# Loading the attention bias in three line ranges with a semaphore each

## The chip, the cores and the metric

The kernel runs on the 8 cores of one Trainium2 chip. Each core works on one image of a batch of eight, with its own copy of all weights, and no core waits for another. The metric is the time of one execution on the device, in microseconds, of the slowest of the eight cores. TensorE (PE), VectorE (DVE), ScalarE (ACT) and GpSimd (POOL) compute. The program issues its DMAs from SP's queue and from ACT's queue.

## What is computed

A MetaFormer block: LayerNorm over channels, attention with a relative position bias, a residual, LayerNorm over tokens, a two-layer feed-forward net with sign-binarized weights and a quantization by the absolute maximum, a second residual. What matters here is the attention, with 8 heads of width 48 over 32 x 32 = 1024 tokens, and its bias:

```python
rel = coords[:, None, :] - coords[None, :, :]          # 32 x 32 positions
hidden = jax.nn.gelu(rel / denom @ mlp_w1 + mlp_b1, approximate=False)
bias = transpose(hidden @ mlp_w2 + mlp_b2, (2, 0, 1))  # (heads, 1024, 1024)
...
attn = jnp.einsum('bhnd,bhmd->bhnm', q * scale, k) + bias
attn = jax.nn.softmax(attn, axis=-1)
out = jnp.einsum('bhnm,bhmd->bhnd', attn, v)
```

The bias of a query and a key depends only on the two differences of their positions, so per head there is one table of 64 x 64 values, from which the whole matrix is read with shifts.

## The kernel before, in words

**The bias.** At the start the table is computed (`hid`, `table_chunk`, `table_out`), written to DRAM (`tab`, SP L452), and read back shifted: `load_bias` (L405) issues one DMA per `r`, and `bias[r*32 + x, slot, head, :]` receives `tab` from `r*64 + x` on, `ROW` = 3808 values. That is 59 lines of 64 and half a line more (the constant `PITCH` is 64). One such DMA moves 32 partitions x 2 heads x 3808 values of 4 bytes = 974,848 bytes (952 KB), and four of them (`RT` = 4) fill one slot: 3.90 MB for a pair of heads. `bias` has two slots. Pairs 0 and 2 use slot 0, pairs 1 and 3 use slot 1.

**Units.** A unit is a pair of heads and a half of the queries: unit u is pair u // 2, half f = u % 2. In each unit DVE takes eight row maxima (`row_max`, L1092, called m{u}.0 to m{u}.7 in the orders), which read scores and bias, and eight score tiles get their bias added (s{u}.0 to s{u}.7): six by DVE (`add_bias`, L1099), two by POOL (L583). Then ACT takes exponentials (L905) and PE multiplies by the values (L721). Which lines of a slot a unit reads follows from `score_bias` and `max_bias`: a first unit (f = 0) reads lines 16 to 59, a second (f = 1) reads lines 0 to 43.

**Orders.** The work of PE, DVE, ACT and POOL in the middle of the kernel stands in four lists written out by hand (`PE_ORDER`, `DVE_ORDER`, `ACT_ORDER`, `POOL_ORDER`). PE's results go through three PSUM buffers in turn (`ring`); a buffer is free again when its reader is done. DVE's list around unit 4 is: qk1.3 (L1069), m3.7, m4.0, m4.1, s2.5, m4.2. PE's there is: m3.7 s2.4 m4.0 pv2.2 ct3 m4.1 m4.2 s2.5.

**Who loads the bias, and behind what.** After the table is in DRAM (semaphore `tab_out`), SP issues the loads r = 0, 1 of pair 0, then all four of pair 1, then four small loads. ACT issues the loads r = 2, 3 of pair 0 (L992, L993): it stands there, between the squares of the first LayerNorm (L859) and the scaled weights (L984), waits for `tab_out` itself, and issues the two. Behind L984 come the square roots (L863) on ACT, and on DVE the lift of the weights (L1219) and the reciprocals (L1055), which PE spreads (L628). For pairs 2 and 3, `next_bias(p)` (L463) on SP waits until both units of pair p - 2 have added their bias, that is, until the slot is free, and then issues four loads. SP's later order is: swap_heads(1), swap_heads(2), next_bias(2), swap_heads(3), load_weights(0) (the feed-forward weights W1), next_bias(3), load_weights(1), load_weights(2).

**Who waits.** One semaphore per pair, `bias_in[p]`, counts 64 when all four loads are in. DVE waits for it ahead of the first maximum of a pair (L1089), POOL ahead of each of its adds (L581).

**After unit 3's adds** POOL folds W1's rows (L559), DVE sums what POOL folded (`row_sums`, L1130), and PE, ACT and DVE go on from there to the end of the attention, the feed-forward layers (L788, L816) and the output.

Of the kernel before, what the change touches and what calls it, by code (L numbers as in the profile page):

```python
# [25 lines left out]
B, C, HT, WD = 8, 384, 32, 32  # L26
# [5 lines left out]
PAIRS = HEADS // 2  # L32
SEAT = P // 2
NT = N // P
RT = P // WD
# [14 lines left out]
PITCH = 2 * HT  # L50
PTS = 2 * HT * PITCH
ROW = (HT + NT * RT - RT - 1) * PITCH + WD
TCH = PTS // HALF
TDY = HALF // PITCH

# [135 lines left out]
def program(nc, sbuf, sem, es, x_v, out_v, tab, qkv_w, qkv_b, proj_w, proj_b, mlp_w1, mlp_b1, mlp_w2, mlp_b2,  # L191
# [7 lines left out]
    xn = sbuf("xn", [P, 2, KC, N], F16)  # L199
    bias = sbuf("bias", [P, 2, 2, ROW])  # L200
    room = sbuf("room", [P, 7680])
# [25 lines left out]
    def f16(flat, cols):  # L227
# [10 lines left out]
          for n in cols]  # L238
# [12 lines left out]
    hid = [(made[0:MH, c * CH:(c + 1) * CH] if c < HID else v_flat[0:MH, (c - HID) * CH:(c - HID + 1) * CH])  # L251
           .rearrange("p (a n) -> p a n", a=2) for c in range(TCH)]
    pre = [qk_flat[0:MH, c * CH:(c + 1) * CH].rearrange("p (a y x) -> p a y x", a=2, x=PITCH) for c in range(TCH)]
    tab_s = zp_flat[:, 4 * N:4 * N + 2 * HALF].rearrange("p (r n) -> p r n", r=2)
# [46 lines left out]
    S = {n: sem("s_" + n) for n in names}  # L301
    x_in = [sem(f"x_in{k}") for k in range(KC)]
    pre_ready = [sem(f"pre_ready{i}") for i in range(2)]
    raw_in = [sem(f"raw_in{i}") for i in range(2)]
    bias_in = [sem(f"bias_in{p}") for p in range(PAIRS)]
    swap_in = [sem(f"swap_in{p}") for p in range(PAIRS)]
    max_in = [sem(f"max_in{i}") for i in range(2)]

# [14 lines left out]
    def read(eng, tile):  # L323

        slot, c = PLACE[tile]
        eng.wait_ge(free[slot], c + 2)
# [8 lines left out]
    def unit(u):  # L335
        return u // 2, u % 2
# [45 lines left out]
    def pre_chunk(eng, ops, c):  # L382
# [2 lines left out]
        ops.tensor_tensor(pre[c], at_y[:, :, c * TDY:(c + 1) * TDY].unsqueeze(3).to_broadcast(whole),  # L385
                          at_x.unsqueeze(2).to_broadcast(whole), ALU.add).then_inc(pre_ready[c % 2], 1)

    def probs(u, j):

        return zp[:, (u * NT + j) % Z, :, :]  # L390
# [11 lines left out]
    block = es.enter_context(nc.Block())  # L402


    def load_bias(eng, p, parts):  # L405

        for r in parts:
            src = bass.AP(tab.tensor, tab.offset + 2 * p * PTS + r * PITCH, [[1, WD], [PTS, 2], [1, ROW]])
            eng.dma_start(bias[r * WD:(r + 1) * WD, p % 2, :, :], src).then_inc(bias_in[p], 16)

    @block.sync
    def _(sp):

        def load_weights(i):
            if i < 2:
                if i == 1:
                    sp.wait_ge(S["signs"], FK)
                else:

                    for step in (("qk", 1, 3), ("v", NT // 2 - 1)):  # L420
                        read(sp, step)

                sp.wait_ge(max_in[1], 32 * (2 + i))
                sp.dma_start(raw[i], (W1, W2)[i].rearrange("(k p) n -> p k n", p=P)).then_inc(raw_in[i], 16)
                return
            sp.wait_ge(S["wp_pads"], 1)
            for hh in range(2):
                sp.dma_start(wp[SEAT * hh:SEAT * hh + D, :, :],
                             proj_w.rearrange("(p t d) n -> t d p n", t=2, d=D)[hh]).then_inc(S["wp_in"], 16)

        with nc.allow_non_contiguous_dma(reason="biases by partition"):
            for k in range(2):
                sp.dma_start(w1c[:, k, :], mlp_w1[k].rearrange("(a p) -> p a", a=2)).then_inc(S["mlp_in"], 16)
            sp.dma_start(b1c, mlp_b1.rearrange("(a p) -> p a", a=2)).then_inc(S["mlp_in"], 16)
            for k in range(KC):
                sp.dma_start(t[:, k, :], x_v[:, k, :]).then_inc(x_in[k], 16)
            sp.wait_ge(S["pads"], 2)
            sp.dma_start(w2p[:, :, 0:HEADS], mlp_w2.rearrange("(a p) n -> p a n", a=2)).then_inc(S["mlp2_in"], 16)
            for c in range(RT):
                sp.dma_start(b2c[c * 32:c * 32 + HEADS, :], mlp_b2.rearrange("(p a) -> p a", a=1))\  # L440
                    .then_inc(S["mlp2_in"], 16)
            sp.dma_start(wtmp, qkv_w.rearrange("(k p) n -> p k n", p=P)).then_inc(S["wqkv_in"], 16)
            sp.wait_ge(S["qkb_pads"], 1)
            for hh in range(2):
                at = qkv_b[hh * D:hh * D + 1]
                sp.dma_start(qkb_in[SEAT * hh:SEAT * hh + D, :],
                             bass.AP(at.tensor, at.offset, [[1, D], [2 * D, 2 * PAIRS]])).then_inc(S["qkb_in_s"], 16)
            sp.dma_start(bv, qkv_b[2 * C:3 * C].rearrange("(a n) -> a n", a=1).to_broadcast([P, C]))\
                .then_inc(S["bv_in"], 16)
            sp.wait_ge(S["tab_ready"], 2)  # L450
            for c in range(RT):
                sp.dma_start(tab.rearrange("h (r c n) -> c h r n", r=2, c=RT)[c], tab_s[c * 32:c * 32 + HEADS, :, :])\  # L452
                    .then_inc(S["tab_out"], 16)
            sp.wait_ge(S["tab_out"], 16 * RT)
            load_bias(sp, 0, range(RT // 2))
            load_bias(sp, 1, range(RT))
        with nc.allow_non_contiguous_dma(reason="biases by partition"):
            sp.dma_start(pb[:, :], proj_b.rearrange("(k p) -> p k", p=P)).then_inc(S["late_in"], 16)
            sp.dma_start(b1s[:, :], b1.rearrange("(k p) -> p k", p=P)).then_inc(S["late_in"], 16)
            sp.dma_start(b2s[:, :], b2.rearrange("(k p) -> p k", p=P)).then_inc(S["late_in"], 16)  # L460
            sp.dma_start(flag[:, :], live_in.to_broadcast([P, 1])).then_inc(S["flag_in"], 16)

        def next_bias(p):  # L463

            u = 2 * p - 3
            for j in range(NT):
                if (u, j) not in POOLED:
                    read(sp, ("s", u, j))
            sp.wait_ge(S["pool_added"], sum(at <= (u, NT - 1) for at in POOLED))
            load_bias(sp, p, range(RT))  # L470

        def swap_heads(p):

            sp.wait_ge(S["qh_ready"], 2 * (p + 1))
            for hh in range(2):
                to, a = seat(1 - hh), seat(hh)
                sp.dma_start(swapped[p][to, 0:N], qk[a, p, QH, :]).then_inc(swap_in[p], 16)
                sp.dma_start(swapped[p][to, N:], qk[a, p, KH, half(1)]).then_inc(swap_in[p], 16)

        swap_heads(1)  # L480
        swap_heads(2)
        next_bias(2)
        swap_heads(3)
        load_weights(0)
        next_bias(3)
        load_weights(1)
        load_weights(2)
        for i, n in enumerate(OWN_OUTS):
            m, f = OUTS[n]
            sp.wait_ge(S["out_ready"], i + 1)  # L490
            sp.dma_start(out_v[:, m, half(f)], t[:, m, half(f)]).then_inc(S["out_done"], 16)
        sp.wait_ge(S["out_done"], 16 * 2 * KC)
# [3 lines left out]
    def _(pool):  # L496
# [8 lines left out]
        n = 0  # L505
# [20 lines left out]
        for hh in range(2):  # L526
            shape(qkb_cs[:, PAIRS:], -D - SEAT * hh, [[0, PAIRS]], 1, CS)
        for c in range(1, TCH, 2):
            pre_chunk(pool, nc.gpsimd, c)

        for s, (k, a) in enumerate(PARTS):
# [4 lines left out]
            src, high, rest = weight_views(k, a)  # L536
            nc.gpsimd.tensor_tensor(rest, src, high, ALU.subtract).then_inc(S["wl_ready"], 1)

        pool.wait_ge(S["tab_made"], TCH)
        nc.gpsimd.memset(v[:, :, :, D:], 1.0).then_inc(S["ones"], 1)  # L540
# [37 lines left out]

        def add_bias(u, j):
            read(pool, ("s", u, j))  # L580
            pool.wait_ge(bias_in[u // 2], 16 * RT)  # L581
            scores = lines(probs(u, j))
            nc.gpsimd.tensor_tensor(scores, scores, score_bias(u, j), ALU.add).then_inc(S["pool_added"], 1)  # L583

# [7 lines left out]
        for i, n in enumerate(SHARED_OUTS):  # L592
            m, f = OUTS[n]
# [6 lines left out]
    def _(pe):  # L600
# [226 lines left out]
        pe.wait_ge(S["mlp2_in"], 16 * (RT + 1))  # L827
        for c in range(TCH):
            table_chunk(c)
# [23 lines left out]
    def _(act):  # L853
# [131 lines left out]

        for c in range(TCH):
            act.wait_ge(pre_ready[c % 2], c // 2 + 1)
            nc.scalar.activation(hid[c], pre[c].rearrange("p a y x -> p a (y x)"), ACT.Gelu).then_inc(S["hid_ready"], 1)
        for f in range(2):
            for k in range(KC):  # L990
                square(0, f, k)
        act.wait_ge(S["tab_out"], 16 * RT)  # L992
        load_bias(act, 0, range(RT // 2, RT))  # L993
        act.wait_ge(S["wqkv_in"], 16)
        high_weights(PARTS[0:KC])
        for f in range(2):
# [20 lines left out]
        for n in SHARED_OUTS:  # L1017
            m, f = OUTS[n]
            nc.scalar.activation(y2[:, m, half(f)], y2[:, m, half(f)], ACT.Copy, scale=sc[:, 1:2]).then_inc(S["scaled"], 1)
        for i, n in enumerate(SHARED_OUTS):  # L1020
            m, f = OUTS[n]
# [5 lines left out]
    def _(dve):  # L1027
# [57 lines left out]
        def row_max(u, n):  # L1085
            p, f = unit(u)
            i, hh = divmod(n, 2)
            if f == 0 and n == 0:
                dve.wait_ge(bias_in[p], 16 * RT)  # L1089
            buf, done = filled(dve, ("m", u, n))  # L1090
            to = hh * HT2 + HT2 - 1 - i
            nc.vector.tensor_tensor_reduce(out=image(buf[:, :]), in0=image(buf[:, :]), in1=max_bias(u, hh, i), scale=1.0,  # L1092
                                           scalar=-3.0e38, op0=ALU.add, op1=ALU.max,
                                           accum_out=cm[:, u % 2, to:to + 1]).then_inc(done, 1)
# [186 lines left out]
        for step, n in FINISH:  # L1281
            m, f = OUTS[n]
# [39 lines left out]
```

## Time and profile before

| | us |
|---|---|
| median of 3 runs | 360.32 (358.94 to 361.5) |
| the profiled execution | 359.84 |
| its span on core 3, the slowest | 357.7 |
| spans of the other cores | 352.6 to 356.9 |
| PE busy on core 3 | 308.8 (86%) |
| DVE busy | 274.7 (77%) |
| ACT busy | 195.4 (55%) |
| POOL busy | 105.0 (29%) |

The span goes from the first to the last instruction of a core; the time of the execution has 2.14 us around it. The page of the profile is that of core 3, and the trace can be asked for every core. Busy time of PE is no measure of the work done: the same matmul is busy for about twice as long while the granted clock is at 0.5. Releasers are inferred: "<-DMA x" says that the wait ended when that transfer landed.

### The profile page before, as it was taken

The numbers are of one execution on the slowest core, as the hardware profiler recorded it, in microseconds if no ns is written. First come the engines' busy times: TensorE is split into PE (matmuls) and PEld (weight loads), VectorE is DVE, ScalarE is ACT, GpSimd is POOL, SyncE is SP. The second block draws the span as 40 slices with busy tenths as digits, with TensorE's granted clock in tenths as the row PEclk, the third lists the DMA queues.
The fourth block names the chain that finished last, engine by engine and source line by source line (L and its number), as shares of the span: only waits on it lengthen the run. The fifth ranks groups of instructions, "written<-read, shape, count | busy, mean of one in ns | idle before, by whom it ended". The sixth has DMA issues, their size and how long they took to land.

```text
span 357.7 us, 4579 instructions; the slowest of 8 cores (352.6 to 357.7 us)
## 1 busy us (share of the span) xinstructions
PE 308.8 (86%) x1720; PEld 126.2 (35%) x1720; DVE 274.7 (77%) x405; ACT 195.4 (55%) x254; POOL 105.0 (29%) x96
## 2 busy tenths in 40 slices
PE   0758878999999997999799998789999999999960
PEld 0326323442332331232122332134355554544450
DVE  6997686679788777988979789654828776589957
ACT  3755420063555473667768777886552565597030
POOL 6806520022022022188702888165002010000001
PEclk9986986899999999999799999999989999999995
DMA  5929999001002796808943700000000000000004
GB/s 161 235 59 230 235 201 167 2 0 44 3 0 45 154 203 128 266 1 155 199 84 110 223 2 1 2 0 2 0 0 2 0 2 0 1 3 0 0 2 176
DMA packets 12902, 27.69 MB, mean 77 GB/s; under 512 B 7056, under 2 KB 9488, under 8 KB 11856
## 3 DMA queue, kind: packets, MB, share of 16 engines
q1 hardware_dynamic: 10432, 25.14, 30.1%
q10 hardware_dynamic: 2448, 2.26, 2.9%
q8 instruction: 14, 0.23, 0.3%
q14 instruction: 8, 0.07, 0.1%
HBM read 24.47 MB, written 1.70 MB: 73 GB/s over the span
## 4 chain that ended last, share of the span: by engine, by line
PE 57%; DVE 14%; ACT 9%; DMA 7%; issue 5%; POOL 4%; ACTq 2%; SPq 1%; DVEq 0%; POOLq 0%
PE acc L721 10%; PE ring L816 9%; PE ring L788 9%; PE ring L704 7%; PE ring L649 6%; DMA bias<-tab 6%; PE ring L768 5%; PE ring L669 5%; POOL xn L559 3%; ACT xn L943 3%; PE ring L687 3%; ACT zp L905 2%; DVE qk L385 2%; DVE ring L1092 2%; DVE prod L1132 1%
## 5 line engine op out<-in xcount | busy, mean ns | idle before, releaser
L1092 DVE CUSTOM_DVE_ANT_1 ring<-ring,bias 128x1024 f32<-128x1024 f32 x64 | 77.6, 1239 | 9.1 <-PE ring L687 6.5
L905 ACT ACTIVATE zp<-zp 128x1024 f32<-128x1024 f32 x64 | 66.1, 1050 | 22.6 <-issue 10.3
L721 PE MATMUL acc<-zp,v 128*64 128x512 f32 x256 | 69.9, 629 | 3.6 <-ACT zp L905 3.6
L583 POOL TENSOR_TENSOR zp<-zp,bias 128x1024 f32<-128x1024 f32 x16 | 37.8, 2364 | 107.9 <-ACT zp L898 107.9
L1099 DVE TENSOR_TENSOR zp<-ring,bias 128x1024 f32<-128x1024 f32 x48 | 57.9, 1220 | 10.1 <-PE ring L704 9.1
L704 PE MATMUL ring<-qk 64*128 64x512 f16 x384 | 50.8, 382 | 1.0 <-DVE qk L1069 0.4
L649 PE MATMUL ring<-xn,room 128*128 128x512 f16 x144 | 33.5, 380 | 1.5 <-DVE xn L376 1.1
L687 PE MATMUL ring<-qk 64*128 64x512 f16 x96 | 26.9, 400 | 8.1 <-DVE cm L1092 3.4
L788 PE MATMUL ring<-xn,room 128*128 128x512 f16 x144 | 31.7, 379 | 0.0
L704 PEld LDWEIGHTS ring<-qk 64*128 64x128 f16 x384 | 15.9, 95 | 37.5 <-issue 13.4
L898 ACT ACTIVATE zp<-ring 128x1024 f32<-128x1024 f32 x16 | 16.4, 1023 | 17.3 <-PE ring L704 15.7
L966 ACT ACTIVATE bias<-ring,b1s 128x512 f32<-128x512 f32 (+1 forms) x25 | 16.5, 670 | 14.6 <-PE ring L788 14.6
L721 PEld LDWEIGHTS acc<-zp,v 128*64 128x64 f32 x256 | 13.2, 137 | 27.0 <-issue 17.7
L816 PE MATMUL ring<-qk,room 128*128 128x512 f16 (+1 forms) x120 | 20.9, 336 | 0.0
L1165 DVE TENSOR_REDUCE am<-bias 128x1 f32<-128x512 f32 (+1 forms) x25 | 15.7, 657 | 5.9 <-ACT bias L966 5.9
L1069 DVE SCALAR_TENSOR_TENSOR qk<-ring,qkb,qk 128x1024 f16<-128x1024 f32 x8 | 10.3, 1284 | 12.8 <-ACT qk L880 12.8
L788 PEld LDWEIGHTS ring<-xn,room 128*128 128x128 f16 x144 | 14.1, 98 | 16.9 <-issue 0.6
L649 PEld LDWEIGHTS ring<-xn,room 128*128 128x128 f16 x144 | 13.1, 98 | 19.6 <-issue 1.8
L687 PEld LDWEIGHTS ring<-qk 64*128 64x128 f16 x96 | 5.9, 94 | 38.2 <-issue 16.7
L576 POOL TENSOR_TENSOR xo<-quot,xo 128x512 f16<-128x512 f32 x8 | 9.3, 1159 | 34.3 <-ACT xo L922 34.3
L880 ACT ACTIVATE qk<-ring,qkb 128x1024 f16<-128x1024 f32 x8 | 8.9, 1116 | 17.5 <-PE ring L649 17.5
L595 POOL TENSOR_TENSOR t<-t,xo 128x512 f32<-128x512 f32 x1 | 1.5, 1494 | 57.6 <-DVE xo L1292 57.6
(151 smaller groups left out, 457.9 us busy)
## 6 DMA issues: line engine op xcount, KB each, us to landing
bias<-tab SPq DMA_DIRECT2D x14, 952.0 KB, 17.7
room<-L_ffn_W SPq DMA_DIRECT2D x2, 2304.0 KB, 10.4
bias<-tab ACTq DMA_DIRECT2D x2, 952.0 KB, 14.6
room<-L_conv_qkv_w SPq DMA_DIRECT2D x1, 1728.0 KB, 10.3
t<-x SPq DMA_DIRECT2D x3, 512.0 KB, 6.4
out<-t SPq DMA_DIRECT2D x5, 256.0 KB, 2.2
qk<-L_conv_proj_w SPq DMA_DIRECT2D x2, 288.0 KB, 4.4
xo<-qk SPq DMA_DIRECT2D x4, 128.0 KB, 2.3
```

The lines of the kernel that those rows point to most:

```text
L583: nc.gpsimd.tensor_tensor(scores, scores, score_bias(u, j), ALU.add).then_inc(S["pool_added"], 1)
L649: last = nc.tensor.matmul(buf[:, half(f)], w[:, k, at:at + P], xn[:, x_s, k, half(f)], start=n == 0, stop=n == len(terms) - 1)
L669: last = nc.tensor.matmul(buf[:, e * HALF:e * HALF + C], xn[:, s, k, at:at + P], w[:, k, QKC:WC], start=n == 0, stop=n == len(terms) - 1)
L687: last = nc.tensor.matmul(buf[:, half(e)], queries, keys, start=True, stop=True)
L704: last = nc.tensor.matmul(buf[:, half(hh)], qk[seat(hh), p, keys, j * P:(j + 1) * P], qk[seat(hh), p, queries, half(1 - f)], start=n == 0, ...
L721: last = nc.tensor.matmul(acc[SEAT * hh:SEAT * (hh + 1), f, :], v[:, j, 2 * p + hh, :], zp[:, (u * NT + j) % Z, hh, :], start=first, stop= ...
L768: last = nc.tensor.matmul(buf[:, 0:HALF], w[:, p, m * P:(m + 1) * P], xo_parts[:, p, f, part, :], start=p == pairs[0] and n == 0, stop=p = ...
L788: last = nc.tensor.matmul(buf[:, 0:HALF], w1t[:, k, o * P:(o + 1) * P], xn[:, s, k, half(f)], start=s == 0 and k == 0, stop=s == 1 and k = ...
L816: last = nc.tensor.matmul(buf, w2t[:, k, m * P:(m + 1) * P], src, start=k == 0 and s == 0, stop=k == FK - 1 and s == 1)
L905: nc.scalar.activation(probs(u, j), probs(u, j), ACT.Exp, scale=SCALE).then_inc(S["p_ready"], 1)
L1092: nc.vector.tensor_tensor_reduce(out=image(buf[:, :]), in0=image(buf[:, :]), in1=max_bias(u, hh, i), scale=1.0, scalar=-3.0e38, op0=ALU.ad ...
L1099: nc.vector.tensor_tensor(lines(probs(u, j)), image(buf[:, :], 2), score_bias(u, j), ALU.add)\
```

## The change

`load_bias` gets a range of values, `first` to `end`, and the semaphore to count, and always issues all four `r`. A slot is cut at `LOW` = 1024 (line 16) and `TOP` = 2816 (line 44). Three semaphores per pair, `bias_in`, `bias_top`, `bias_low`, count the ranges. Pairs 0 and 1 load `LOW` to `ROW` first and 0 to `LOW` behind it, all from SP; ACT loads no bias any more and no longer waits for `tab_out`. Pairs 2 and 3 load `TOP` to `ROW` as soon as the first unit of the pair before in the slot has added its bias (`next_top`), then, when the second has, `LOW` to `TOP` and 0 to `LOW`. DVE now waits ahead of the first maximum of every unit: for `bias_in` (and `bias_top`, from pair 2 on) in a first unit, for `bias_low` in a second. The four orders are the same.

```diff
+LOW, TOP = (HT // 2 * PITCH, (HT + HT // 2 - RT) * PITCH)
...
-    bias_in = [sem(f"bias_in{p}") for p in range(PAIRS)]
+    bias_in, bias_top, bias_low = ([sem(f"bias_{n}{p}") for p in range(PAIRS)] for n in ("in", "top", "low"))
...
+    def bias_there(eng, u):
+        p, f = unit(u)
+        if f == 1:
+            eng.wait_ge(bias_low[p], 16 * RT)
+            return
+        eng.wait_ge(bias_in[p], 16 * RT)
+        if p > 1:
+            eng.wait_ge(bias_top[p], 16 * RT)
...
-    def load_bias(eng, p, parts):
-        for r in parts:
-            src = bass.AP(tab.tensor, tab.offset + 2 * p * PTS + r * PITCH, [[1, WD], [PTS, 2], [1, ROW]])
-            eng.dma_start(bias[r * WD:(r + 1) * WD, p % 2, :, :], src).then_inc(bias_in[p], 16)
+    def load_bias(eng, p, first, end, done):
+        for r in range(RT):
+            src = bass.AP(tab.tensor, tab.offset + 2 * p * PTS + r * PITCH + first, [[1, WD], [PTS, 2], [1, end - first]])
+            eng.dma_start(bias[r * WD:(r + 1) * WD, p % 2, :, first:end], src).then_inc(done, 16)
...
-            load_bias(sp, 0, range(RT // 2))
-            load_bias(sp, 1, range(RT))
+            load_bias(sp, 0, LOW, ROW, bias_in[0])
+            load_bias(sp, 0, 0, LOW, bias_low[0])
+            load_bias(sp, 1, LOW, ROW, bias_in[1])
+            load_bias(sp, 1, 0, LOW, bias_low[1])
...
-        def next_bias(p):
-            u = 2 * p - 3
+        def added(u):
             for j in range(NT):
                 if (u, j) not in POOLED:
                     read(sp, ("s", u, j))
             sp.wait_ge(S["pool_added"], sum(at <= (u, NT - 1) for at in POOLED))
-            load_bias(sp, p, range(RT))
+
+        def next_top(p):
+            added(2 * p - 4)
+            load_bias(sp, p, TOP, ROW, bias_top[p])
+
+        def next_bias(p):
+            added(2 * p - 3)
+            load_bias(sp, p, LOW, TOP, bias_in[p])
+            load_bias(sp, p, 0, LOW, bias_low[p])
...
         swap_heads(1)
+        next_top(2)
         swap_heads(2)
         next_bias(2)
         swap_heads(3)
         load_weights(0)
+        next_top(3)
         next_bias(3)
...
         def add_bias(u, j):
             read(pool, ("s", u, j))
-            pool.wait_ge(bias_in[u // 2], 16 * RT)
+            bias_there(pool, u)
...
-        act.wait_ge(S["tab_out"], 16 * RT)
-        load_bias(act, 0, range(RT // 2, RT))
         act.wait_ge(S["wqkv_in"], 16)
...
-            if f == 0 and n == 0:
-                dve.wait_ge(bias_in[p], 16 * RT)
+            if n == 0:
+                bias_there(dve, u)
```

## Rows read from the trace of the kernel before

**Rows 1.** Spans and mean granted clock of the cores
```profile
core 3: 357.7 us, clock 0.943
core 4: 352.6 us, clock 0.960
```

**Rows 2.** The page, chain that ended last, by line
```profile
PE acc L721 10%; PE ring L816 9%; PE ring L788 9%; PE ring L704 7%; PE ring L649 6%; DMA bias<-tab 6%; PE ring L768 5%; PE ring L669 5%; POOL xn L559 3%; ACT xn L943 3%; PE ring L687 3%; ACT zp L905 2%; DVE qk L385 2%; DVE ring L1092 2%; DVE prod L1132 1%
```

**Rows 3.** Core 3, chain in order of time, 15 to 60: start us, us, what
```profile
22.62 2.37 DMA tab<-zp
...
25.01 0.38 ACTq L409
...
25.43 0.44 ACTq L409
```

**Rows 4.** Core 3, timeline 17 to 52: start us, us, work, idle before and its releaser
```profile
21.13 3.62 ACT L859 ACTIVATE zp<-xo 128x512 f32<-128x512 f32 x6 [3.77 <-DVE xo L1040]
24.00 2.88 DVE L1049 TENSOR_TENSOR zp<-zp 128x512 f32<-128x512 f32 x4
...
25.91 2.31 ACT L984 ACTIVATE room<-room 128x768 f16<-128x768 f32 x3 [1.17 <-DMA tab<-zp]
...
28.26 1.76 DVE L1219 TENSOR_SCALAR room<-room 128x2304 f32<-128x2304 f32 x1 [1.38 <-ACT room L984]
...
30.32 3.66 PE L628 MATMUL ring<-ident,rstd 128*128 128x128 f32 x16 [1.15 <-DVE rstd L1055]
...
48.80 1.23 DVE L1092 CUSTOM_DVE_ANT_1 ring<-ring,bias 128x1024 f32<-128x1024 f32 x1 [0.49 <-PE ring L687]
```

**Rows 5.** Core 3, timeline of SP: bias loads of pairs 0/1 and 2
```profile
25.01 2.87 SPq L409 DMA_DIRECT2D bias<-tab  x6
...
117.24 2.90 SPq L409 DMA_DIRECT2D bias<-tab  x4
```

**Rows 6.** Core 3, timeline of DVE: qk1.3, m4.0, s2.5, row sums
```profile
134.56 1.28 DVE L1069 SCALAR_TENSOR_TENSOR qk<-ring,qkb,qk 128x1024 f16<-128x1024 f32 x1 [0.89 <-ACT qk L880]
...
139.30 1.23 DVE L1092 CUSTOM_DVE_ANT_1 ring<-ring,bias 128x1024 f32<-128x1024 f32 x1 [2.26 <-DMA bias<-tab]
...
141.73 1.23 DVE L1099 TENSOR_TENSOR zp<-ring,bias 128x1024 f32<-128x1024 f32 x1
...
170.56 0.30 DVE L1130 TENSOR_REDUCE rs<-part 128x12 f32<-128x144 f32 x1 [0.59 <-POOL part L559]
```

**Rows 7.** Core 3, timeline of PE: m4.1 and m4.2
```profile
138.09 0.39 PE L687 MATMUL ring<-qk 64*128 64x512 f16 x1
...
140.65 0.39 PE L687 MATMUL ring<-qk 64*128 64x512 f16 x1 [2.17 <-DVE cm L1092]
```

**Rows 8.** Core 2, timeline of DVE: qk1.3, m4.0, row sums
```profile
132.24 1.28 DVE L1069 SCALAR_TENSOR_TENSOR qk<-ring,qkb,qk 128x1024 f16<-128x1024 f32 x1 [0.89 <-ACT qk L880]
...
135.67 1.23 DVE L1092 CUSTOM_DVE_ANT_1 ring<-ring,bias 128x1024 f32<-128x1024 f32 x1 [0.95 <-DMA bias<-tab]
...
166.96 0.30 DVE L1130 TENSOR_REDUCE rs<-part 128x12 f32<-128x144 f32 x1 [0.63 <-POOL part L559]
```

**Rows 9.** Core 5, timeline of DVE: qk1.3, m4.0, row sums
```profile
132.85 1.28 DVE L1069 SCALAR_TENSOR_TENSOR qk<-ring,qkb,qk 128x1024 f16<-128x1024 f32 x1 [0.89 <-ACT qk L880]
...
137.55 1.23 DVE L1092 CUSTOM_DVE_ANT_1 ring<-ring,bias 128x1024 f32<-128x1024 f32 x1 [2.21 <-DMA bias<-tab]
...
170.49 0.30 DVE L1130 TENSOR_REDUCE rs<-part 128x12 f32<-128x144 f32 x1 [0.64 <-POOL part L559]
```

**Rows 10.** The page, GB/s moved in 40 slices of 8.94 us
```profile
GB/s 161 235 59 230 235 201 167 2 0 44 3 0 45 154 203 128 266 1 155 199 84 110 223 2 1 2 0 2 0 0 2 0 2 0 1 3 0 0 2 176
```

**Rows 11.** Stretch 138 to 144, core 5: busy by engine, PEclk, DMA share, GB/s
```profile
138.00:144.00 6.00, 5.11 (x22) 1.14 (x22) 5.06 (x8) 1.92 (x3) 0.50 (x1) 0.72 0.37 89
```

**Rows 12.** The same stretch on core 3
```profile
138.00:144.00 6.00, 3.83 (x25) 1.01 (x24) 4.70 (x6) 1.90 (x4) 2.21 (x1) 1.00 0.39 81
```

## The prediction

> **What bounds the kernel now.** I read the spans of the cores first. They do the same work on different images, yet core 3 takes 357.7 us and core 4 takes 352.6, and the slower has the lower mean clock [rows 1]. The metric is the slowest core, so a part counts by what it does there. Next I read the chain that ended last. Its DMA share is easily misread: "DMA bias<-tab 6%" [rows 2] is one transfer of some 20 us, followed back to its issue, while engines worked beside it. What the transfer costs is the idle time in front of whoever waited. So I looked for waits whose releaser is a transfer that the change touches. On core 3 there are two.
>
> The first is at the front. The table lands in DRAM at 22.62 + 2.37 = 24.99, and the chain then goes through ACT's issue of two bias loads [rows 3]. ACT was done with its squares at 21.13 + 3.62 = 24.75 and starts the weights at 25.91, after 1.17 us of idle time [rows 4]. DVE's lift (L1219) waits 1.38 us for those weights, and PE's spread (L628) waits 1.15 us for DVE's reciprocals behind the lift [rows 4]. So the three engines stand in one line behind ACT.
>
> The second is at the first maximum of unit 4. DVE stands 2.26 us at m4.0 until pair 2's bias is in [rows 6], and PE stands 2.17 us behind DVE [rows 7]. Cores 2 and 5 show it too, with 0.95 and 2.21 us [rows 8, 9]. Whether it reaches the end can be read by comparing cores. From qk1.3 to the row sums core 3 takes 170.56 - 134.56 = 36.00 us, without its wait 33.74 [rows 6]. Core 2 takes 34.72, without its wait 33.77 [rows 8]. The rest is the same to 0.03 us, so all of the wait arrives at the row sums. Nothing between absorbs it.
>
> **The change, part by part.**
>
> *ACT issues no bias loads.* What goes is the wait for the table and the two issues (0.38 and 0.44 us) [rows 3]. The weights can start at 24.75 plus about 0.04, so 25.91 becomes 24.79: 1.12 us. Is something else late next? DVE's lift needs DVE free of its square sums, at 24.00 + 2.88 = 26.88. The weights would end at 24.79 + 2.31 = 27.10, so ACT still sets the lift. PE has 1.15 us of idle time in front of L628 [rows 4], just enough. I take 1.12 us. The bounds are 0 (a limit that I do not see in the reciprocals) and 1.17 (the idle time).
>
> *SP issues all of pair 0, lines 16 up first.* Four loads of 32 x 2 x 2784 x 4 bytes are 2.85 MB. From 44.7 to 53.6 us, with SP's loads of pair 1 alone under way, 201 GB/s were moved [rows 10]. At that rate pair 0's first part takes 14.2 us and lands near 39.2. Its reader m0.0 starts at 48.80 and waits for PE, not for the bias [rows 4]; moved up by 1.12 it starts at 47.7. So this costs nothing, hidden by the projections, with 8.5 us to spare. Without that cover each us late would be a us. Lines 0 to 15 (1.05 MB, 5.2 us more) are read a whole unit later. Pair 1's bytes come behind the same total as before.
>
> *Pair 2's lines 44 up are loaded early.* These are 1.02 MB. SP issues them when unit 0 has added its bias. The wait stands ahead of swap_heads(2) in SP's queue, and what is behind it is that swap. But the swap itself waits for qk1.2, which stands behind all of unit 0 in PE's, DVE's and ACT's lists, so it isn't made later. The queue is nearly empty at that time, 3 and 0 GB/s in the slices from 89 to 107 us [rows 10]. Cost: nothing. The same holds for pair 3: next_top(3) stands ahead of next_bias(3), whose wait for unit 3 is longer than its own for unit 2.
>
> *Pair 2's rest.* Today four loads, 3.90 MB, are issued from 117.24 on [rows 5] and the last lands when m4.0 starts, 139.30 [rows 6]: 22.06 us. Then only lines 16 to 43 have to come, 32 x 2 x 1792 x 4 x 4 bytes = 1.84 MB, 0.47 of the bytes. By bytes that is 10.4 us, so 127.6. DVE is free for m4.0 at 139.30 - 2.26 = 137.04. The bounds are 22.06 us (the shorter rows are no faster in all, and the wait stays) and something under 10.4. I take 10.4, since this row is the same transfer from the same source; 9 us of cover make the exact value unimportant. Lines 0 to 15 land some 6 us later and are read in unit 5.
>
> What is late next? m4.1 leaves PE at 138.09 + 0.39 = 138.48 [rows 7], while DVE would be through with m4.0 at about 137.04 + 1.15 = 138.19. So m4.1 starts at about 138.52 and ends its 1.15 us at 139.67. PE runs m4.2 right behind m4.1; today s2.5 starts on DVE 141.73 - 140.65 = 1.08 us after m4.2 started on PE [rows 6, 7], which then would be about 139.5. So s2.5 starts near 139.8 in place of 141.73. Of the 2.26 us, 1.93 us come through on core 3, and 0.33 go to PE. On core 2, by the same step, 0.95 - 0.33 = 0.62.
>
> *New waits.* DVE's wait for `bias_low` at the first maximum of every second unit, and POOL's, find their semaphore done long before. A satisfied wait has no row of its own; I count 0, and the seven more that DVE executes could hardly be seen.
>
> *Pair 3.* It gets the same cover, but core 3 shows no wait there today. Gain: 0.
>
> The sum on core 3: 357.7 - 1.12 - 1.93 = 354.65. With the 359.84 - 357.7 = 2.14 us around the span it is 356.8. That execution is 0.48 us under the median of the runs, 360.32; against the median the sum gives 357.3. I forecast 357.0. Core 4 by the same terms stays below 352, so a core with more cold stretches, as core 3 is now, still sets the time.
>
> **The rivals.**
>
> *The clock gives more back.* On core 5 the stretch from 138 to 144 had a granted clock of 0.72 on average, a mix of the two levels 2.4 and 1.2 GHz, just after PE had stood behind m4.0 [rows 11]. Without its wait core 5 takes 37.64 - 2.21 = 35.43 us from qk1.3 to the row sums [rows 9], 1.69 more than core 3, whose clock stayed at 1.00 [rows 12]. So the wait can cost a second time. The core that sets a run's time may be one of these, and then 1.7 us more go: about 355.2. The Trainium skill's page "TensorE: Matmul & The Clock Gate", Part 1, says that idling throttles the array to half its clock and that activity releases it. By that rule each such wait risks the second cost; cores 5 and 3 show that it happens on one and not on the other. Against it: core 3 is the slowest and has no such loss in that place.
>
> *One of the two gains is given back.* If the front is held by something that the rows don't show (a reciprocal, a port), 359.84 - 1.93 = 357.9 remains. If the shorter rows of pair 2 are slow or another wait takes the place of the one at m4.0, 358.7.
>
> *It doesn't show.* The slowest core is set by its cold stretches: core 3 is 5.1 us behind core 4 [rows 1], and at most 2.26 of it can be the wait [rows 6]. If shifted work draws other cold stretches, both gains can drown: about 360.
>
> *Slower.* One queue with rows of 11 kB in place of two queues with 15 kB might move fewer bytes a second. The place is m0.0. Pair 0's 2.85 MB have from 25.01 to 47.7, so the wait begins below 126 GB/s; the loss passes all gains (3.05 us) below about 111 GB/s, and at 97 it is 3.6 us slower: 363.5. Against it stand the 201 GB/s of a single queue [rows 10].
>
> **How the numbers follow.** Both gains with cold stretches as now: 0.55, with a range of its own from 355.8 to 358.2, since the runs of before differ by 2.6 us among themselves. The clock gives more: 0.20. One gain only: 0.15. Nothing seen: 0.06. Slower: 0.04. The range, 355.0 to 359.0, holds the first three but for their ends. Over 1% (what a measurement of this kernel tells from no change) is below 356.7: most of the second case and four in ten of the first, 0.41. Within 1%: the rest of these, one gain only, nothing seen, and a quarter of the slower case, 0.56. Slower: 0.03.
>
> **What would show it.** In the changed profile ACT's L984 should follow the last L859 at once, at about 24.8, and m0.0 should start near 47.7. No "<-DMA bias<-tab" of more than 0.2 us should stand ahead of L1092 on any core, and s2.5 should follow m4.1 at once. From qk1.3 to the row sums each core should take about 34.1 us, and none 35.4. Pair 2's lines 16 to 43 should land some 10 us after their issue. Wrong would be: a wait at m0.0 for the bias, SP late at a swap, or a chain from qk1.3 to the row sums as long as now.

## The result, and the profile after

| | before | after |
|---|---|---|
| median, measured side by side (20 runs each) | 359.48 us | 361.0 us |
| ratio, 95% interval | | 1.0040 (1.0021 to 1.0058) |
| the profiled execution | 359.84 us | 359.92 us |
| its slowest core | core 3, 357.7 us | core 5, 358.1 us |
| its fastest core | core 4, 352.6 us | core 0, 354.2 us |

The change makes the kernel 0.4% slower. Forecast were 357.0 us and a range from 355.0 to 359.0; the time lies above it. The spans of the cores lie closer together now: the slowest is 0.4 us longer than the slowest before, the fastest 1.6 us longer than the fastest before. They answer to [rows 1]:

```profile
core 0: 354.2 us, clock 0.959
...
core 3: 357.2 us, clock 0.957
core 4: 357.5 us, clock 0.958
core 5: 358.1 us, clock 0.953
```

The two gains that were forecast are there. At the front (timeline of core 5; lines moved by 21 to 23, so L859 is now L882, L984 is L1007, L1092 is L1113) ACT goes from its squares straight to the weights, with no idle time in brackets, and m0.0 starts at 47.83. In [rows 4], on core 3, the weights started at 25.91 after 1.17 us of idle time, and m0.0 at 48.80:

```profile
21.43 3.62 ACT L882 ACTIVATE zp<-xo 128x512 f32<-128x512 f32 x6 [3.77 <-DVE xo L1061]
24.96 2.29 ACT L1007 ACTIVATE room<-room 128x768 f16<-128x768 f32 x3
...
47.83 1.23 DVE L1113 CUSTOM_DVE_ANT_1 ring<-ring,bias 128x1024 f32<-128x1024 f32 x1 [0.50 <-PE ring L710]
```

Over the eight cores the median start of m0.0 went from 49.01 to 47.92, 1.09 us. Behind qk1.3 DVE no longer waits for pair 2's bias. This is DVE's timeline on core 5, which answers to [rows 9]; in order qk1.3, m4.0, m4.1, s2.5, then the reciprocal of unit 1's sums, then the row sums:

```profile
131.34 1.28 DVE L1090 SCALAR_TENSOR_TENSOR qk<-ring,qkb,qk 128x1024 f16<-128x1024 f32 x1 [0.89 <-ACT qk L903]
...
133.90 1.23 DVE L1113 CUSTOM_DVE_ANT_1 ring<-ring,bias 128x1024 f32<-128x1024 f32 x1
...
135.30 1.23 DVE L1113 CUSTOM_DVE_ANT_1 ring<-ring,bias 128x1024 f32<-128x1024 f32 x1
...
136.59 1.22 DVE L1120 TENSOR_TENSOR zp<-ring,bias 128x1024 f32<-128x1024 f32 x1
...
156.76 0.20 DVE L1133 RECIPROCAL rc<-sums 128x8 f32<-128x8 f32 x1 [5.46 <-DMA sums<-xo]
...
171.73 0.29 DVE L1151 TENSOR_REDUCE rs<-part 128x12 f32<-128x144 f32 x1
```

m4.0 has no bracket where [rows 9] has 2.21 us, and s2.5 follows m4.1 at once. But some 15 us later begins a wait that was not there: 5.46 us at the reciprocal (`nc.vector.reciprocal`, L1112 before, L1133 now) for a transfer called `sums<-xo`. From qk1.3 to the row sums core 5 now takes 171.73 - 131.34 = 40.39 us; before it took 37.64. The other seven cores take 39.10 to 40.12, where before they took 34.72 to 37.23. Their waits at the reciprocal are 3.9 to 5.3 us.

What is this transfer? When a unit's products are done, ACT copies them with the row that holds the sums of the exponentials (L933) and issues two transfers of 2 KB (L940), which spread the sums over the partitions. DVE takes their reciprocal; the one of unit 1 stands ahead of s3.5 in DVE's list, so s3.5 and all behind it wait. On core 5 ACT issues this unit's two at 145.61, on its own queue:

```profile
144.99 0.59 ACT L933 ACTIVATE xo<-acc 128x512 f32<-128x512 f32 x1
145.61 1.27 ACTq L940 DMA_DIRECT2D sums<-xo  x2
```

SP's timeline on core 5 shows what is under way then: W1 (2304 KB) from 137.99 on, and, from 141.91 on, pair 3's lines 44 up (the row groups these four with the eight of `next_bias(3)`, issued from 164.33 on):

```profile
137.99 0.40 SPq L435 DMA_DIRECT2D room<-L_ffn_W  x1
141.91 26.46 SPq L420 DMA_DIRECT2D bias<-tab  x12
```

The list of DMA issues for 130 to 147 on core 5 (KB each, median us from issue to landing) puts them side by side:

```profile
room<-L_ffn_W SPq DMA_DIRECT2D x1, 2304.0 KB, 16.0
bias<-tab SPq DMA_DIRECT2D x4, 248.0 KB, 11.4
sums<-xo ACTq DMA_DIRECT2D x2, 2.0 KB, 10.0
```

Two KB take 10.0 us, and the second of the two is in at 156.7, when W1 (137.99 + 16.0 = 154.0) and the last of the bias lines (156.9) are through. Windows of 2 us on core 5 (busy us of PE, PEld, DVE, ACT, POOL with counts, then PEclk, DMA share, GB/s) show what stands meanwhile, and what it costs afterwards:

```profile
150.00:152.00 2.00, 1.94 (x12) 0.39 (x8) 1.29 (x2) 1.86 (x3) 1.93 (x1) 1.00 0.94 172
152.00:154.00 2.00, 0.00 (x0) 0.00 (x0) 0.00 (x0) 0.00 (x0) 0.00 (x0) 0.99 0.71 164
154.00:156.00 2.00, 0.00 (x0) 0.00 (x0) 0.00 (x0) 0.00 (x0) 1.86 (x2) 0.50 0.31 96
156.00:158.00 2.00, 0.89 (x9) 0.92 (x11) 1.24 (x3) 0.00 (x0) 1.84 (x3) 0.50 0.01 2
158.00:160.00 2.00, 2.00 (x15) 1.11 (x12) 1.81 (x4) 1.06 (x1) 1.78 (x3) 0.50 0.07 2
160.00:162.00 2.00, 2.00 (x13) 0.58 (x13) 0.19 (x1) 0.27 (x1) 1.84 (x3) 0.80 0.03 8
162.00:164.00 2.00, 1.75 (x10) 0.29 (x6) 2.00 (x2) 1.28 (x2) 1.70 (x4) 1.00 0.01 1
```

From 152 to 156 PE, DVE and ACT are empty. Then PE works at the lower level of the clock, 0.50 (1.2 GHz), until about 161. POOL is late too: it has no W1 to fold until 154.06:

```profile
154.06 1.80 POOL L582 TENSOR_TENSOR xn<-room 128x768 f32<-128x768 f32 x1 [2.13 <-DMA room<-L_ffn_W]
```

The chain that ended last, on core 5, the slowest (stretch 140 to 175), goes through the same transfer, so this is the path and no side effect:

```profile
145.61 0.54 ACTq L940
...
146.18 10.55 DMA sums<-xo
...
156.76 0.21 DVE rc L1133
```

### The profile page after: what moved, and what is told of

The parts are those of the page before. It is cut to its first block, busy times and chain, and to the rows that moved or that the text cites. A ratio compares the mean times of both kernels' runs of the same rounds, so it can differ in the third digit from the quotient of the medians.

```text
span 358.1 us, 4613 instructions; the slowest of 8 cores (354.2 to 358.1 us)
## 1 busy us (share of the span) xinstructions
PE 303.7 (85%) x1720; PEld 124.3 (35%) x1720; DVE 273.4 (76%) x405; ACT 195.3 (55%) x254; POOL 105.2 (29%) x96
## 4 chain that ended last, share of the span: by engine, by line
PE 59%; DVE 12%; ACT 9%; DMA 8%; issue 5%; POOL 3%; SPq 1%; ACTq 1%; DVEq 0%; POOLq 0%
PE ring L839 9%; PE ring L811 9%; PE acc L744 8%; PE ring L672 8%; PE ring L727 6%; PE ring L791 5%; PE ring L692 4%; DMA room<-L_ffn_W 3%; POOL xn L582 3%; DMA sums<-xo 3%; DVE ring L1113 3%; ACT xn L966 3%; PE ring L710 2%; DMA bias<-L_conv_mlp_b 2%; ACT zp L928 2%
## 5 line engine op out<-in xcount | busy, mean ns | idle before, releaser
L1113 DVE CUSTOM_DVE_ANT_1 ring<-ring,bias 128x1024 f32<-128x1024 f32 x64 | 77.5, 1237 | 6.8 <-PE ring L710 6.4
L727 PE MATMUL ring<-qk 64*128 64x512 f16 x384 | 50.1, 378 | 2.8 <-DVE cm L1113 1.7
L710 PE MATMUL ring<-qk 64*128 64x512 f16 x96 | 25.9, 384 | 5.4 <-DVE qk L1090 2.3
L727 PEld LDWEIGHTS ring<-qk 64*128 64x128 f16 x384 | 15.6, 94 | 38.7 <-issue 12.2
L811 PEld LDWEIGHTS ring<-xn,room 128*128 128x128 f16 x144 | 14.1, 99 | 16.8 <-issue 0.6
L791 PE MATMUL ring<-xo,room 128*128 128x512 f16 x72 | 17.5, 401 | 0.8 <-issue 0.8
## 6 DMA issues: line engine op xcount, KB each, us to landing
room<-L_conv_qkv_w SPq DMA_DIRECT2D x1, 1728.0 KB, 11.6
```

What stands on the lines that cost most here:

```text
L710: last = nc.tensor.matmul(buf[:, half(e)], queries, keys, start=True, stop=True)
L727: last = nc.tensor.matmul(buf[:, half(hh)], qk[seat(hh), p, keys, j * P:(j + 1) * P], qk[seat(hh), p, queries, half(1 - f)], start=n == 0, ...
L791: last = nc.tensor.matmul(buf[:, 0:HALF], w[:, p, m * P:(m + 1) * P], xo_parts[:, p, f, part, :], start=p == pairs[0] and n == 0, stop=p = ...
L811: last = nc.tensor.matmul(buf[:, 0:HALF], w1t[:, k, o * P:(o + 1) * P], xn[:, s, k, half(f)], start=s == 0 and k == 0, stop=s == 1 and k = ...
```

## The experiments

All are changes to the kernel after, each measured beside runs of the kernel before on the same chip. "D" is the stretch from qk1.3 to the first row sums, over the eight cores of the profiled execution.

**Only pair 3's early load undone.** Its four loads go back behind unit 3, between the middle and the lower lines.

```diff
         def next_bias(p):
             added(2 * p - 3)
             load_bias(sp, p, LOW, TOP, bias_in[p])
+            if p == 3:
+                load_bias(sp, p, TOP, ROW, bias_top[p])
             load_bias(sp, p, 0, LOW, bias_low[p])
...
-        next_top(3)
```

> The change without its early load for pair 3: lines 44 up of pair 3 come behind lines 16 to 43, after unit 3's adds; all else as in the changed kernel. Theory T (pair 3's early megabyte runs beside W1 and keeps the bulk traffic up past 155 us, so unit 1's sums, a 2 KB transfer, land 4 to 5.5 us late for DVE's reciprocal): the wait at the reciprocal falls under 1 us, W1 lands about 11 us after its issue instead of 14 to 16, qk1.3 to the row sums takes about 34.1 us, and the time is about 3 us under before (ratio 0.991). Rival W (W1 alone does it, since the sums now come 1.9 us sooner after W1's issue): the wait stays at 3 us or more, qk1.3 to the row sums stays above 37 us, and the time is that of before or above.

Measured: 355.0 us, ratio 0.9894 (0.9859 to 0.9929). D is 34.10 to 34.12 us on all cores. On core 5 DVE takes the reciprocal without a wait (timeline; qk1.3, reciprocal, row sums):

```profile
132.60 1.28 DVE L1091 SCALAR_TENSOR_TENSOR qk<-ring,qkb,qk 128x1024 f16<-128x1024 f32 x1 [0.89 <-ACT qk L904]
...
152.41 0.20 DVE L1134 RECIPROCAL rc<-sums 128x8 f32<-128x8 f32 x1
...
166.71 0.30 DVE L1152 TENSOR_REDUCE rs<-part 128x12 f32<-128x144 f32 x1 [0.63 <-POOL part L583]
```

The DMA issues of 130 to 150 on core 5: with W1 alone beside them the sums take 3.3 us, and W1 takes 11.4 in place of 16.0:

```profile
room<-L_ffn_W SPq DMA_DIRECT2D x1, 2304.0 KB, 11.4
...
sums<-xo ACTq DMA_DIRECT2D x2, 2.0 KB, 3.3
```

And PE's clock stays up through the stretch that was empty (windows of core 5):

```profile
152.00:154.00 2.00, 2.00 (x22) 0.97 (x20) 2.00 (x5) 1.12 (x2) 2.00 (x2) 1.00 0.00 0
154.00:156.00 2.00, 2.00 (x18) 0.69 (x15) 1.44 (x3) 1.28 (x2) 1.92 (x2) 1.00 0.07 2
```

So one edit of the three carries the whole loss. Against the kernel after it is worth 1.0040 / 0.9894 = 1.0148, 5.3 us. Core 5's two traces agree: its span differs by 358.1 - 352.3 = 5.8 us, and its D by 40.39 - 34.11 = 6.28.

**The front alone.** Pairs 0 and 1 as in the change; pairs 2 and 3 whole, behind both units.

```diff
             added(2 * p - 3)
-            load_bias(sp, p, LOW, TOP, bias_in[p])
-            load_bias(sp, p, 0, LOW, bias_low[p])
+            load_bias(sp, p, 0, ROW, bias_in[p])
...
-        next_top(2)
...
-        next_top(3)
```

> Only the front of the change: pairs 0 and 1 loaded by SP in two ranges, ACT without bias loads; pairs 2 and 3 whole, behind both units, as in the kernel before. If the front's gain is real and nothing absorbs it, m0.0 comes 1.0 to 1.2 us earlier, the wait at m4.0 stays at 1 to 2.3 us, and the time falls by 1.1 us (ratio 0.997). If it is given back: ratio 1.000.

Measured: 359.28 us, ratio 1.0004 (0.9977 to 1.0031). m0.0 starts at 47.54 to 48.62, as in the change, but the time doesn't show it. The waits at m4.0 are back, and this run shows what they cost. Cores 0, 3, 5 and 6 wait 1.0 to 1.4 us and have D from 34.79 to 35.19; cores 1, 2 and 7 wait 2.4 to 2.6 us and have D from 37.73 to 39.21, far more than the wait explains. Core 4 waits 2.33 us and has 36.11, no more than the wait explains. The windows of core 1 show where the rest comes from; PE was nearly idle, then had half its clock:

```profile
136.00:138.00 2.00, 0.51 (x4) 0.24 (x6) 1.86 (x3) 0.00 (x0) 0.71 (x1) 0.68 0.24 52
138.00:140.00 2.00, 2.00 (x10) 0.49 (x8) 1.19 (x3) 0.00 (x0) 0.00 (x0) 0.50 0.04 8
140.00:142.00 2.00, 2.00 (x8) 0.29 (x6) 1.84 (x3) 1.32 (x2) 0.00 (x0) 0.50 0.75 189
142.00:144.00 2.00, 2.00 (x8) 0.29 (x4) 1.23 (x1) 1.22 (x3) 0.00 (x0) 0.61 1.00 231
```

Core 4 kept its clock behind nearly the same wait:

```profile
138.00:140.00 2.00, 0.88 (x8) 0.31 (x8) 2.00 (x3) 0.00 (x0) 0.61 (x1) 1.00 0.17 37
```

In the kernel before, too, core 1 waited 1.88 us and has a D of 37.23, core 3 waited 2.26 and has 36.00. So the length of the wait alone does not decide whether the second cost comes; what does is not shown.

**Pair 2's split alone.** Front and pair 3 as in the kernel before.

```diff
         def next_bias(p):
             added(2 * p - 3)
+            if p == 3:
+                load_bias(sp, p, 0, ROW, bias_in[p])
+                return
...
-        next_top(3)
...
+        act.wait_ge(S["tab_out"], 16 * RT)
+        load_bias(act, 0, 0, ROW, bias_in[0], range(RT // 2, RT))
```

> Only pair 2's part: front and pair 3 as in the kernel before, pair 2's lines 44 up behind unit 0 and its rest in two ranges behind unit 1. Theory T: the wait at m4.0 is gone, qk1.3 to the row sums takes about 34.1 us on every core, no wait of over 1 us at the reciprocal, time 1.9 us lower (ratio 0.995). Rival W: the sums come 1.9 us sooner after W1's issue and wait for W1, 3 us or more at the reciprocal, and the time is that of before or above.

Measured: ratio 0.9914 (0.9887 to 0.9941), 3.1 us faster. D is 34.08 to 34.14 on every core, m0.0 is back at 48.77 to 49.63. The time was forecast to fall by 1.9 us. This one edit brings most of what the first experiment has.

**Pair 3's early load alone.** Front and pair 2 as in the kernel before, `next_top(3)` kept.

```diff
         def next_bias(p):
             added(2 * p - 3)
+            if p == 2:
+                load_bias(sp, p, 0, ROW, bias_in[p])
+                return
...
-        next_top(2)
...
+        act.wait_ge(S["tab_out"], 16 * RT)
+        load_bias(act, 0, 0, ROW, bias_in[0], range(RT // 2, RT))
```

> Only pair 3's part: front and pair 2 as in the kernel before, pair 3's lines 44 up behind unit 2, beside W1. Theory T: the sums of unit 1 now wait for the longer bulk traffic, 3 to 6 us at the reciprocal, on top of the wait at m4.0; qk1.3 to the row sums takes 38 us or more, and the time is 3 to 6 us above before (ratio 1.008 to 1.017). Rival W: no wait at the reciprocal, as before, and the time is unchanged.

Measured: 361.17 us, ratio 1.0063 (1.0033 to 1.0093). Each core now waits twice. The list of waits on core 3 (us in all, times, longest), with a D of 40.96:

```profile
DVE ring L1115 <- DMA bias<-tab: 2.5, 1, 2.5
DVE rc L1135 <- DMA sums<-xo: 2.5, 1, 2.5
```

The waits at the reciprocal are 1.0 to 3.2 us here, against 3.9 to 5.5 in the change, and D goes from 35.64 to 41.00. Rival W, no wait at the reciprocal, fell; but the waits and the loss are smaller than Theory T had them (3 to 6 us, a ratio from 1.008 up). So the parts don't add up: with the wait at m4.0 still there the early load costs 0.6%, without it 1.5%. The cure of the one wait lengthens the other.

**The early load behind the sums.** `next_top(3)` stays early, but waits until unit 1's sums are in.

```diff
+            if p == 3:
+                sp.wait_ge(S["sums_in"], 64)
             load_bias(sp, p, TOP, ROW, bias_top[p])
```

> The changed kernel, but SP holds pair 3's early load back until unit 1's sums have landed. Theory T (the sums land when the bulk traffic in flight has drained): at their issue only W1 is in flight, so they land about 2 to 4 us later, no wait at the reciprocal over 1 us, qk1.3 to the row sums about 34.1 us, ratio to before about 0.990, as with the load behind unit 3. Rival R (any early load for pair 3 collides, whenever it starts): unit 2's sums or W1 are late instead, qk1.3 to the row sums above 36 us, ratio 0.997 or more.

Measured: ratio 0.9881 (0.9839 to 0.9922), D from 34.07 to 35.34. The gain is whole again, with the same bytes loaded some 10 us later. With four runs it can't be told from loading them behind unit 3. DVE now waits for unit 2's sums in places, 2.6 us on core 0 (list of waits), so part of Rival R is there, too small to show in the time:

```profile
DVE rc L1135 <- DMA sums<-xo: 2.6, 1, 2.6
```

**Half of the early load.** Two of pair 3's four loads stay early.

```diff
-            load_bias(sp, p, TOP, ROW, bias_top[p])
+            load_bias(sp, p, TOP, ROW, bias_top[p], range(RT if p == 2 else RT // 2))
```

> The changed kernel with half of pair 3's early load: r = 0, 1 of lines 44 up beside W1 (0.5 MB), r = 2, 3 behind lines 16 to 43. Theory T by bytes: the bulk traffic ends about 2.5 us sooner than in the changed kernel, the wait at the reciprocal falls from 3.9 to 5.5 to 1.4 to 3 us, qk1.3 to the row sums to 35.5 to 38 us, ratio to before 0.993 to 1.000. Rival S (a second load of whatever size beside W1 does it): the wait stays at 4 us or more and the ratio at 1.004.

Measured: ratio 0.9944 (0.992 to 0.9969), between none (0.9894) and all (1.0040). The waits at the reciprocal are 0 to 3.6 us. D is 34.07 to 34.08 on the three cores where the wait is 0.2 us or less, and up to 38.07 elsewhere. The cost grows with what is loaded early; whether by the bytes or by the number of loads (two or four), this run does not separate.

**W1 behind the sums.** The early load goes ahead of W1, which waits until unit 1's sums are in.

```diff
-        load_weights(0)
         next_top(3)
+        sp.wait_ge(S["sums_in"], 64)
+        load_weights(0)
```

> The changed kernel with pair 3's early load alone in flight: SP issues it ahead of W1 and holds W1 back until unit 1's sums have landed. Theory T: one megabyte alone drains by about 148 us, the sums land in 2 to 4 us, no wait at the reciprocal; W1 lands only at about 159, so POOL's folds wait for W1 instead, qk1.3 to the row sums is 39 us or more and the ratio 1.00 or more. Rival S (the early load alone is enough to hold the sums): the wait at the reciprocal stays at 3 us or more as well.

Measured: ratio 1.0224 (1.0165 to 1.0282) from two runs, the slowest of all. Unit 1's sums land in 2.7 to 4.2 us beside the early load alone, and no core waits for them. With W1 alone (the first experiment) no core waits for unit 1's either, so it takes the two together. The list of waits on core 1:

```profile
POOL xn L583 <- DMA room<-L_ffn_W: 12.2, 1, 12.2
...
DVE rc L1134 <- DMA sums<-xo: 3.7, 1, 3.7
```

The 3.7 us are a wait for unit 2's sums, which now run beside W1. A late W1 costs by POOL's folds, 6.4 to 12.2 us of waiting. The kernel after also bounds the rival that W1's lateness is what slows the change: there POOL waits at most 2.5 us in all, and on cores 0, 2 and 6 not at all, yet D is 39.10, 39.61 and 39.17 there.

**The front made later.** As the first experiment, but ACT waits for `tab_out` and issues all four upper loads of pair 0, and SP goes on when they have landed.

```diff
-            load_bias(sp, 0, LOW, ROW, bias_in[0])
+            sp.wait_ge(bias_in[0], 16 * RT)
...
+        act.wait_ge(S["tab_out"], 16 * RT)
+        load_bias(act, 0, LOW, ROW, bias_in[0])
```

> The kernel with pair 3's load put back, but ACT issues all four first loads of pair 0 behind its wait for the table, twice what it issued before the change; SP goes on when they have landed. The front's cost is so made larger: ACT's weights start about 2.0 us later than with SP's loads, m0.0 at about 50.0. If the front carries to the end, the time is 2.0 us above the kernel with pair 3's load put back (ratio to before about 0.995). If the draw of cold stretches on the slowest core drowns it: ratio 0.989 to 0.991.

Measured: 358.96 us, ratio 1.0006 (0.9985 to 1.0028), D from 34.08 to 34.12. m0.0 starts at 49.76 to 51.42, in the median 2.26 us later than in the first experiment, and the ratio is 1.1% higher, 4 us. So time lost at the front does arrive at the end. The loss is twice the 2.0 us forecast; where the rest comes from is not shown. SP's later loads are held back here, too, but no core waits for the bias.

**The front as before and as after, without any later wait.** Two kernels with pair 3's early load undone: one where ACT waits for `tab_out` and issues r = 2, 3 of pair 0, one where SP issues all (the first experiment again, on another chip).

```diff
-            load_bias(sp, 0, LOW, ROW, bias_in[0])
+            load_bias(sp, 0, LOW, ROW, bias_in[0], range(RT // 2))
...
+        act.wait_ge(S["tab_out"], 16 * RT)
+        load_bias(act, 0, LOW, ROW, bias_in[0], range(RT // 2, RT))
```

> The kernel with pair 3's load put back, but ACT waits for the table and issues r = 2, 3 of pair 0's first range again, as it did in the kernel before. Beside the kernel with SP's loads in the same call this prices the front alone where no wait stands at m4.0. If the front's gain carries to the end: m0.0 1.0 to 1.2 us later than with SP's loads and the time 1.1 us above it (0.003 of the ratio). If the cold stretches drown it, as they seem to do where the wait at m4.0 is still there: the two ratios differ by less than 0.001.

> The kernel with pair 3's load put back, on the same chip as the one with ACT's two loads, to be compared with it: m0.0 at about 48.1, no wait over 0.5 us at m4.0 or at the reciprocal, qk1.3 to the row sums 34.1 us on all cores, ratio to before about 0.989, and 0.003 under the other if the front's gain carries to the end.

Measured: ratios 0.9922 (0.9896 to 0.9948) and 0.9913 (0.9879 to 0.9948). m0.0's median start is 49.04 with ACT's issues and 48.26 without. The difference in the ratio, 0.09%, has the right sign but is lost in intervals of a quarter of a per cent and more. In these two runs the stretch from m0.0 to the addition qk1.1 takes 28.5 to 31.4 us by core. That spread is larger than the term to be measured.

## Why the prediction was wrong, point by point

*ACT issues no bias loads: the mechanism was right, its worth in the median stays open.* The sum gave 1.12 us at the front; m0.0 starts 1.09 us earlier. The front alone gave 1.0004 (0.9977 to 1.0031), which leaves less than 0.9 us of gain in the median; the two pairs of kernels with and without it differ by 0.1% (the last two) and 0.2% (pair 2's split alone against the first experiment), each within the error of the ratios. The 0.2% is 1.1 us between the means of the runs on one chip, 356.1 and 355.0, about the term that was forecast; but these two kernels also cut pair 3 differently. That it is nothing is not shown either, since a later front costs.

*SP issues all of pair 0: right, with the rate too high.* No wait for the bias stands at m0.0 on any core, so the slower rival (a queue under 111 GB/s) fell. On core 5 the last of pair 0's upper loads landed 17.9 us after the first was issued, where 14.2 were forecast, at 43.2; m0.0 started 4.6 us later, so about half of the cover of 8.5 us was used.

*Pair 2's lines early, and pair 2's rest: right, and undersized.* The wait at m4.0 is gone on all cores. Pair 2's lines 16 to 43, issued from 114.03 on, were all in 11.6 us later on core 5, where 10.4 were forecast; the cover made this unimportant, as the text said. For core 3 the sum was 36.00 - 1.93 = 34.07 us, and "each core should take about 34.1 us, and none 35.4": 34.10 to 34.12 in the first experiment, 34.08 to 34.14 with pair 2's split alone. In the median it is worth 3.1 us (2.1 to 4.1) in place of 1.93. The first rival's mechanism is the likely reason: on some cores the wait costs a second time through the clock, on cores 1 and 5 before, and on 1, 2 and 7 in the front-alone run. That such a core sets the time is seen in one of these two traces (core 2, front alone) and not in the other (core 3, before, kept its clock there), so the reason is argued and not shown. The Trainium skill's page "TensorE: Matmul & The Clock Gate", Part 1, has idling throttle the array to half its clock; the front-alone run agrees on core 1, with 0.50 behind its wait, while core 4 stayed at 1.00.

*Pair 3: this is the step that failed.* The prediction put it so: "Cost: nothing. The same holds for pair 3", and later "It gets the same cover, but core 3 shows no wait there today. Gain: 0." For pair 2 the cost was judged by what else moves at that time, 3 and 0 GB/s. For pair 3 the text looked only at the order of waits in SP's queue, and not at the same row once more: the slice from 143 to 152 in [rows 10] reads 266 GB/s. That is W1, issued just ahead. And it asked who waits behind SP, not which transfers of other queues share the time. Removing this load alone is worth 5.3 us by the ratios, and most of what lies between 361.0 and 355.0, which were not measured side by side.

The trace of before had shown the price, in a place where nobody paid. On core 3 (lists of DMA issues of 147 to 153, then of 165 to 180) the sums take 2.0 us where only W1's last 1.3 us were left, and 12.0 us beside pair 3's bias load:

```profile
sums<-xo ACTq DMA_DIRECT2D x2, 2.0 KB, 2.0
...
sums<-xo ACTq DMA_DIRECT2D x2, 2.0 KB, 12.0
```

The same core's timeline shows issue and reading of both. The second is read 17.8 us after its issue, so 12 us are hidden; the first is read 5.5 us after, and that is all the cover that this transfer has in unit 1:

```profile
150.76 1.18 ACTq L917 DMA_DIRECT2D sums<-xo  x2
...
156.30 0.20 DVE L1112 RECIPROCAL rc<-sums 128x8 f32<-128x8 f32 x1
...
172.04 1.18 ACTq L917 DMA_DIRECT2D sums<-xo  x2
...
189.86 0.20 DVE L1112 RECIPROCAL rc<-sums 128x8 f32<-128x8 f32 x1
```

With these rows the step could have been priced. W1 took 10.9 us on this core, and 1.02 MB at the 201 GB/s of [rows 10] make 5.1 us more, so the bulk would end some 16 us after W1's issue at 141.20; in the kernel after it ended 16.8 to 18.9 us after it, by core. The sums are issued 150.76 - 141.20 = 9.6 us after W1, so, landing with the bulk as in the second row, they are in 6.4 us after their issue or later, against 5.5 us of cover: by this estimate a wait of 1 us at least. The cure of m4.0 then moves the sums forward: on core 5 they are issued 7.6 us after W1, they land after 10.0 us, and 5.46 us of waiting remain.

*The sum and its range.* Without the failed step the sum's 356.8 and the first rival's 355.2 stand against 355.0, and 356.3 on another chip, both within the range. That they come so near is partly luck, since pair 2 gave more than its term and the front's is not measured. With it, none of the cases named the place. "Another wait takes the place of the one at m4.0" was a rival, but inside the same load, and priced at one gain lost. "A chain from qk1.3 to the row sums as long as now" was named as a sign of being wrong, and that sign came.

## What to carry to other kernels

Before a load is moved forward, list every transfer, however small and on whichever queue, that will be issued while it is under way, and compare its landing time under load with the time until its reader comes. Here 1 MB that is first read at m6.0 (185.14 on core 5, issued at 141.91) delayed 4 KB that PE, DVE and ACT needed at once. Of three line ranges with a semaphore each, only pair 2's brings a time that can be measured; the best of these kernels leave pair 3's load where it was, or put it behind the sums, and take about 1% off.

## What the runs showed of the hardware

A small transfer on one queue is not independent of a large one on another. The 2 KB of `sums<-xo` landed in 2.0 us beside the last 1.3 us of W1 (core 3, before), in 2.2 to 3.5 beside W1's tail (first experiment, by core), 8.8 to 10.0 us beside W1 and 1 MB of bias, and 12.0 us beside 3.9 MB, each time about when the bulk was through. It need not take until then: with W1 behind the sums, core 1 issued unit 2's at 152.03 and had them by 161, in 7.9 us, while W1, issued at 150.49, took 13.7, until 164.2.

The lists of packets of core 3 in the kernel before, for 172.1 to 178 and for 179 to 182, show more of how it waits (queue, packets, MB, share of 16 engines; q1 moves the bias, and q10, by its count and its 0.00 MB, the sums):

```profile
q1 hardware_dynamic: 107, 1.26, 103.2%
...
q1 hardware_dynamic: 48, 0.72, 117.2%
q10 hardware_dynamic: 46, 0.00, 1.8%
```

The sums were issued at 172.04, and for 6 us no packet of theirs shows. Then they go about one for one with those of the bias, which have 0.72 MB / 48 = 15 KB each. The Trainium skill's page "DMA: Bandwidth & Descriptors", section "Queues, rings and completion order", has each engine take turns between queues, a whole packet at a time. By that rule the small transfer waits for packets ahead of it and not for the queue. The second stretch agrees, with 46 small packets beside 48 large ones; what holds the first 6 us is not shown.

W1 itself pays for company: by core it took 8.7 to 11.7 us in the first experiment and 9.7 to 16.0 beside the early bias lines.
